# Edge stage of a graph network: split fp16 attributes, a bias pass, sums kept in PSUM

### What does this kernel compute?

```python
q, k, v = x_norm @ Wq.T + bq, x_norm @ Wk.T + bk, x_norm @ Wv.T + bv      # per node, 256
dk = silu(edge_attr @ Wdk.T + bdk)                                       # per edge, 64 -> 256
dv = silu(edge_attr @ Wdv.T + bdv)
attn = sum(q[dst] * k[src] * dk, axis=1)
attn = silu(attn) * cosine_cutoff(edge_weight)
msg = v[src] * dv * attn[:, None]
agg = segment_sum(msg, dst, num_segments=3125)
out = x + agg @ Wo.T + bo
```

### Which lines change?

Attributes are no longer used as float32. During the first aggregation VectorE takes their peak; during the second and third, each chunk takes four attribute pieces, which ScalarE and VectorE split into a high and a low fp16 part that the sync engine's queue writes to HBM (128 rows: 64 high and 64 low). In the edge stage an attribute tile is 128 rows of fp16, and dk and dv are the sum of three fp16 matmuls: by the high and the low part of the weights, and one of 128 rows for the bias. The attribute tiles get a ring of five groups. The scatter of a group accumulates into four PSUM rows, indexed by how far a step's window is from the group's first one; VectorE adds the first row into the sums, multiplied by a flag that says whether the window before was the same, and ScalarE copies the other three. The one-hot matrix is made by one VectorE comparison per group and scaled by one ScalarE pass per step; pairing takes two steps, the messages four steps, and the gate four scores in one instruction. The gathers' index copy is made once in five groups. The loops hold ten groups in place of two. The lines that these replace are in the listing above and are left out of the diff.

```diff
+            def split_attr(c):
+                for r in range(2):
+                    for b in range(2):
+                        at = c * (4 * SPLIT_COLS) + (attr_split * SPLIT_PIECES + 2 * r + b) * SPLIT_COLS
+                        sp.dma_start(attr_raw[:, b, :], io["attr_t"][:, bass.ds(at, SPLIT_COLS)]).then_inc(attr_in[b], 16)
+                    for b in range(2):
+                        sp.wait_ge(attr_rest, c * 4 + 2 * r + b + 1)
+                        sp.sem_inc(tick, 1)
+                        at = c * (4 * SPLIT_COLS) + (attr_split * SPLIT_PIECES + 2 * r + b) * SPLIT_COLS
+                        for part, (of, done) in enumerate(((attr_high, high_stored), (attr_low, low_stored))):
+                            for half in range(2):
+                                sp.dma_start(
+                                    io["attr_parts"][part * ATTR:(part + 1) * ATTR,
+                                                     bass.ds(at + half * (EDGES_P // 2), SPLIT_COLS)],
+                                    of[half * ATTR:(half + 1) * ATTR, b, :]).then_inc(done[b], 16)
             def move_chunk(c):
+                if attr_split is not None:
+                    split_attr(c)
...
+                    if attr_peak:
+                        for piece in range(PEAK_PIECES // CHUNKS):
+                            dve.wait_ge(attr_in[piece % 2], j * (16 * PEAK_PIECES // CHUNKS) + (
+                                par * (PEAK_PIECES // CHUNKS // 2) + piece // 2 + 1) * 16)
+                            nc.vector.tensor_reduce(
+                                keep["attr_peaks"][:, bass.ds(j * (2 * PEAK_PIECES // CHUNKS) + par * (
+                                    PEAK_PIECES // CHUNKS) + piece, 1)], keep["attr_slots"][:, piece % 2, :], AX.X,
+                                ALU.max, apply_absolute_value=True).then_inc(attr_seen, 1)
+                    if attr_split is not None:
+                        for r in range(2):
+                            for b in range(2):
+                                dve.wait_ge(low_stored[b], j * 128 + (2 * par + r) * 32 + 1)
+                                dve.wait_ge(attr_rounded, j * 8 + par * 4 + 2 * r + b + 1)
+                                nc.vector.scalar_tensor_tensor(
+                                    attr_low[:, b, :], attr_raw[:, b, :], keep["attr_scale"][:, 0:1], attr_high[:, b, :],
+                                    ALU.mult, ALU.subtract).then_inc(attr_rest, 1)
...
+            if attr_peak:
+                chain = Chain(dve, chain_sem)
+                dve.wait_ge(attr_seen, PEAK_PIECES)
+                chain(nc.vector.reduce_max(attr_scale.peak[:, :], keep["attr_peaks"], axis=AX.X))
+                nc.vector.nop().then_inc(attr_scale.peaked, 1)
+                attr_scale.on_vector(nc, dve, chain)
...
+        column = outer.sb("column", [1, EDGE_STEPS], I32)
+        packed = outer.sb("packed", [1, GROUPS // 2], I32)
+        same = outer.sb("same", [P, GROUPS])
+        total = outer.sb("total", [P, NODE_TILES + G - 1, D])
...
+        w_high = outer.sb("w_high", [P, 2 * D], F16)
+        w_low = outer.sb("w_low", [P, 2 * D], F16)
+        bias_parts = outer.sb("bias_parts", [P, 2 * D], F16)
+        bias_row = outer.sb("bias_row", [P, P], F16)
+        d_scale = outer.sb("d_scale", [P, 1])
...
+                for half in range(2):
+                    sp.dma_start(w[half * ATTR:(half + 1) * ATTR, :], io["w_dkv"][0:ATTR, :]).then_inc(weights, 16)
+                    sp.dma_start(bias[half:half + 1, :], io["w_dkv"][ATTR:ATTR + 1, :]).then_inc(weights, 16)
...
+            @block.gpsimd
+            def _(pool):
+                nc.gpsimd.memset(total[:, :, :], 0.0).then_inc(cleared, 1)
+            @block.tensor
+            def _(pe):
+                scale.on_tensor(nc, pe, keep["ident"][:, :])
...
+                own(nc.vector.tensor_scalar(w_high[:, :], w[:, :], w_scale[:, 0:1], None, ALU.mult))
+                own(nc.vector.scalar_tensor_tensor(w_low[:, :], w[:, :], w_scale[:, 0:1], w_high[:, :], ALU.mult,
+                                                   ALU.subtract))
...
+                own(nc.vector.scalar_tensor_tensor(bias_parts[0:2, :], bias_high[:, :], less[:, 0:1], bias[:, :], ALU.mult,
+                                                   ALU.add))
...
+            attr = sc.sb("attr", [P, RING * G, P], F16)
...
+            src_now = sc.sb("src_now", [P, 2, RING * G], I32)
             d_kv = sc.sb("d_kv", [P, U, 2 * D])
+            spot_hot = sc.sb("spot_hot", [P, 2, G // 2, P, 2], F16)
...
+            ps_m = sc.ps("ps_m", [P, G, D])
...
+                def step(g, m, at):
+                    if at is not None:
+                        sp.wait_ge(multiplied, g * G + (m + 1) * G)
                         sp.sem_inc(tick, 1)
...
+                        load_attr(m % RING, at)
...
+                nc.gpsimd.memset(zero[:, :], 0.0).then_inc(set_up, 1)
+                with pool.Fori(0, LOOPS) as i:
+                    for m in range(BODY):
+                        turn, first = divmod(m, RING)
+                        pool.wait_ge(messaged, i * BODY + m + 1)
                         pool.sem_inc(tick, 1)
...
+                        if first == 0:
+                            nc.gpsimd.tensor_copy(src_now[:, turn, :], src_row[
+                                :, bass.ds(i * (BODY * G) + m * G, RING * G)]).then_inc(sources, 1)
+                            pool.wait_ge(sources, i * 2 + turn + 1)
+                            pool.sem_inc(tick, 1)
+                        for k in range(G):
+                            step = first * G + k
                             nc.gpsimd.indirect_dma_start(
...
+                                kv[:, m % 2 * G + k, :], None, io["kv"],
+                                bass.IndirectOffsetOnAxis(ap=src_now[:, turn, step:step + 1], axis=0),
+                                bounds_check=NODES_P - 1).then_inc(gathered[m % 2 * G + k], 16)
...
+                def make(i, m, value):
+                    g = i * BODY
+                    base = window_of(value)
+                    pe.wait_ge(paired, g * 2 + 2 * m + 2)
                     pe.sem_inc(tick, 1)
...
+                    pe.wait_ge(picks, g + m + 1)
+                    pe.sem_inc(tick, 1)
+                    for k in range(G):
+                        at = base if k == 0 else nc.s_assert_within(
+                            base + steps_on(value, k), 0, NODE_TILES - 1,
+                            skip_runtime_bounds_check_because="the chip counted these windows itself")
+                        for part in range(2):
+                            last = nc.tensor.matmul(
+                                ps_q[:, k // 2, k % 2, :], pick[:, m % 2 * G + k, :],
+                                q_parts[:, bass.ds(at, 1), part, :].rearrange("p a f -> p (a f)"),
+                                start=(part == 0), stop=(part == 1))
+                        if k % 2:
+                            last.then_inc(q_picked, 1)
+                    turn, slot = divmod(m, RING)
+                    pe.wait_ge(attr_in[slot], i * (BODY // RING * 16 * G) + (turn + 1) * (16 * G))
+                    pe.sem_inc(tick, 1)
+                    for k in range(G):
+                        pe.wait_ge(activated, g * G + m * G + k + 1)
+                        pe.sem_inc(tick, 1)
+                        nc.tensor.matmul(ps_d[:, k, :], attr[:, slot * G + k, :], w_high[:, :], start=True, stop=False)
+                        nc.tensor.matmul(ps_d[:, k, :], attr[:, slot * G + k, :], w_low[:, :], start=False, stop=False)
+                        nc.tensor.matmul(ps_d[:, k, :], bias_row[:, :], bias_parts[:, :], start=False,
                                          stop=True).then_inc(multiplied, 1)
...
+                def scatter(g, m, value):
+                    pe.wait_ge(copied, g + m + 1)
...
+                    pe.wait_ge(messaged, g + m + 3)
...
+                    nc.tensor.matmul(ps_m[:, 2, 0:8], zero[:, 0:P], zero[:, 0:8], start=True, stop=True)
+                    for k in range(G):
+                        to = ps_m[:, 0, :] if k == 0 else ps_m[:, bass.ds(steps_on(value, k), 1), :].rearrange(
+                            "p a f -> p (a f)")
+                        pe.wait_ge(hots, g * G + m * G + k + 2 * G + 1)
...
+                        last = nc.tensor.matmul(to, hot[:, m % 2 * G + k, :], message[:, m % 2 * G + k, :],
+                                                start=(k == 0), stop=True, skip_group_check=True)
+                    last.then_inc(scattered, 1)
...
+                def activate(g, m, tiles):
+                    for k in tiles:
+                        act.wait_ge(messaged, g + m + 1)
...
+                        act.wait_ge(multiplied, g * G + m * G + k + 1)
+                        act.sem_inc(tick, 1)
+                        nc.scalar.activation(d_kv[:, m % 2 * G + k, :], ps_d[:, k, :], ACT.Silu,
```

(160 more changed lines are left out.)

412 lines of the change are left out of this document (182 added, 230 removed).

### What does the profiler show before the change?

One profiled execution on the slowest core, in us unless ns is written; L12 is line 12 of the kernel. 1 busy time (PEld: TensorE's weight loads), 2 busy tenths in 40 slices (PEclk: granted clock), 3 DMA queues, 4 the chain that ended last, 5 costly groups with the idle time before them and its releaser, 6 DMA issues. The chain is left out here.

```text
span 2388.7 us, 45231 instructions
## 1 busy us (share of the span) xinstructions
PE 1884.4 (79%) x8943; PEld 1129.6 (47%) x8944; DVE 1393.7 (58%) x3768; ACT 936.4 (39%) x2303; POOL 550.8 (23%) x627
## 2 busy tenths in 40 slices
PE   4766666995996599798577999899898999765984
PEld 2444443553554355454344555555555555442553
DVE  8766775005203500177676888888888888753006
ACT  2155654000100100032016777778777777611000
POOL 1000000000000100000106555556555565410001
PEclk7556667997998799899798999999999999978997
DMA  2000001655104300322335666666666666585614
GB/s 87 4 1 0 0 0 55 197 157 182 54 21 126 115 22 29 102 88 66 98 118 155 183 177 175 176 173 179 180 176 180 172 182 176 155 283 154 204 51 141
DMA packets 227814, 286.32 MB, mean 120 GB/s; under 512 B 23848, under 2 KB 192112, under 8 KB 227763
## 3 DMA queue, kind: packets, MB, share of 16 engines
q1 hardware_dynamic: 186499, 147.61, 20.4%
q0 software_dynamic: 41280, 138.31, 19.6%
HBM read 224.80 MB, written 61.02 MB: 120 GB/s over the span
## 5 line engine op out<-in xcount | busy, mean ns | idle before, releaser
L1498 PE MATMUL edge_ps_d<-edge_w,edge_attr 65*128 65x512 f32 x880 | 444.8, 629 | 84.8 <-DMA edge_attr<-attr_t 83.4
L1477 POOL DMA_INDIRECT edge_kv<-kv,edge_src_now x440 | 459.7, 1045 | 201.1 <-issue 105.3
L814 PE MATMUL agg_sums<-first_adj,agg_parts 128*128 x2400 | 418.4, 337 | 54.7 <-DVE agg_parts L768 54.7
L814 PEld LDWEIGHTS agg_sums<-first_adj,agg_parts 128*128 128x128 f16 x2400 | 236.1, 99 | 237.8 <-issue 73.4
L1498 PEld LDWEIGHTS edge_ps_d<-edge_w,edge_attr 65*128 65x128 f32 x880 | 158.3, 198 | 233.0 <-issue 229.6
L1606 DVE SCALAR_TENSOR_TENSOR edge_prod<-edge_ps_q,all_q_scale,edge_kv 128x256 f32<-128x256 f32 x440 | 202.8, 478 | 99.8 <-DMA edge_kv<-kv,edge_src_now 96.9
L1549 ACT ACTIVATE edge_d_kv<-edge_ps_d 128x512 f32<-128x512 f32 x440 | 233.9, 600 | 38.5 <-PE edge_ps_d L1498 37.4
L1524 PE MATMUL edge_ps_m<-edge_message,edge_hot 128*128 128x256 f32 x880 | 218.9, 393 | 5.3 <-DVE edge_message L1619 5.3
L1524 PEld LDWEIGHTS edge_ps_m<-edge_message,edge_hot 128*128 128x128 f32 x880 | 175.0, 199 | 82.1 <-issue 61.7
L621 ACT ACTIVATE first_adj<-build_part 128x1200 f32 x136 | 159.3, 1171 | 120.5 <-PE build_part L654 98.4
L1629 DVE TENSOR_TENSOR edge_total<-edge_total,edge_ps_m 128x256 f32 x440 | 181.0, 411 | 26.3 <-PE edge_ps_m L1524 25.0
(11 more groups left out here) (268 smaller groups left out, 1983.9 us busy)
## 6 DMA issues: line engine op xcount, KB each, us to landing
adj_copy<-first_adj SPq DMA_DIRECT2D x8, 2500.0 KB, 9.9
second_adj<-adj_copy SPq DMA_DIRECT2D x6, 2500.0 KB, 10.0
edge_attr<-attr_t SPq DMA_DIRECT2D x440, 32.5 KB
edge_dst_all<-dst_place SPq DMA_DIRECT2D x110, 128.0 KB, 4.0
agg_t<-agg_staged SPq DMA_DIRECT2D x64, 200.0 KB, 1.9
agg_raw<-x SPq DMA_DIRECT2D x75, 128.0 KB, 2.1
gcn_agg<-agg_t SPq DMA_DIRECT2D x75, 128.0 KB, 2.1
edge_kv<-kv,edge_src_now POOLq DMA_INDIRECT x440, 4.6
```

What stands on the lines that cost most here:

```text
L814: last = nc.tensor.matmul(ps[:, par, h, 0:CHUNK], parts[:, s, part, h * P:(h + 1) * P], adj[:, s, bass.ds((j * 2 + par) * CHUNK, CHUNK)], ...
L1477: nc.gpsimd.indirect_dma_start(kv[:, k, :], None, io["kv"], bass.IndirectOffsetOnAxis(ap=src_now[:, k:k + 1], axis=0), bounds_check=NODES_ ...
L1498: nc.tensor.matmul(ps_d[:, k % G, :], attr[:, k, :], w[:, :], start=True, stop=True).then_inc(multiplied, 1)
```

### What were the times without the change?

| what | value |
|---|---|
| median of three runs | 2385.84 us (2383.21 to 2388.03) |
| profiled execution | 2390.31 us, span 2388.7 us |
| busy over the span | PE 1884.4, DVE 1393.7, ACT 936.4, POOL 550.8 us |
| attribute matmuls, L1498 | 880, 629 ns each in mean |
| gathers, L1477 | 440, 1045 ns each on POOL, median 4.6 us from issue to landing |
| pairing L1606, score L1613, message L1619, add L1629 on DVE | 440 each, 478, 416, 474 and 411 ns |
| idle of DVE before the pairings | 99.8 us, most of it ended by the gather's DMA |
| hot matrix on ACT, L1569 and L1573 | 440 each, 390 and 478 ns |

### What did the forecast say?

The gather loop bounds the edge stage at 6.6 us a group, TensorE and ScalarE close behind, so 6.7 against 7.4: about 77 us saved, less about 12 and 8 added, net about -60: 2325 us, range 2240 to 2375.

### Faster or slower?

The edit cost 5.7% of the run time.

The changed kernel takes 2521.89 us (2519.39 to 2525.89), the kernel before 2386.82 us beside it: a ratio of 1.057, with a 95% interval of 1.0549 to 1.0591. It is 135 us slower, where 60 us faster had been forecast. The profiled execution's span is 2517.8 us, against 2388.7.

The account below looks back on a forecast made before the run.

Parts of the forecast that it names:

- the split of the attributes: Second and third aggregations: SP issues its loads and stores serially beside chunks of some 17 us of TensorE work; about 8 us added.
- the loop from the messages over four gathers to the last pairing: Edge stage: this loop through the gathers spans two groups and closes at TensorE's pace, 14.8 / 2 = 7.4 us a group.
- the step of the gathers or their landing: Edge stage: the change takes nothing off the gathers' 1.3 us step or their landing; landing grows a little.
- (8.8 + 4.4) / 2: Edge stage: the gather loop's two terms after the change, halved because it spans two groups: 6.6 us a group.
- The first: Edge stage: from the end of messages to the last pairing, about 9.6 us before the change and 8.8 after.
- the index copy: Edge stage, gathers: its absence saves about 0.8 us of the loop in four groups of five.
- The second: Edge stage: pairing, scores, adds and messages, some 5.2 us, shrink to about 4.4 us on VectorE.
- The forecast gain of 77 us: Edge stage: 110 groups, each 0.7 us shorter at 6.7 us in place of 7.4, save about 77 us.
- about 5.6 us of work a group: Edge stage: TensorE's busy time plus its address arithmetic, close behind the gather loop's 6.6 us.
- Setup and preparation: Before the edge loop: weight scale and split with its chain of small steps, and preparation, add about 12 us.
- The way named for a slower kernel: Edge stage: register arithmetic and the scatter's one PSUM buffer hold 7.4 us, setup costs 20 us: 2405 us; slower 0.07.

### Why was the prediction wrong?

- **The main cause: the split of the attributes was priced at 8 us and costs about 138.** The prediction saw that the sync engine issues the split's transfers serially beside chunks of some 17 us of TensorE work, but took them for hidden and entered 8 us for both aggregations. In the trace a chunk's split is two rounds, each of two loads, their landing, ScalarE, VectorE and eight stores, and takes 19.6 us, more than the 16.9 us of a whole chunk before. The sync engine also has the chunk's own stores, their landing and, in the third aggregation, the counts that TensorE waits for. The chunks went from 16.9 to 22.7 us and from 18.6 to 28.2 us. With the split left out the third aggregation ended 138.4 us earlier and the kernel took 2405.0 us in place of 2521.9. The step that failed is this overlap: the sync engine's list was never added up and set against the chunk, though the split alone put 20 transfers per chunk on it. The trace of the kernel before had the parts: 0.4 to 0.5 us per issue on this queue, 2.1 us from issue to landing of a 128 KB load, 0.5 to 0.6 us for a pass over 400 columns on ScalarE or VectorE. An estimate from these is 8 to 9 us for a round and 16 to 18 for two, as long as TensorE's whole chunk before anything else is issued.
- **The order of the lists was a cost of its own.** With the load of the relation counts moved ahead of the split, and nothing else changed, the kernel took 2482.4 us: 39.5 us less. TensorE's last matmuls of a chunk wait for these counts. With the split issued by GpSimd in place of the sync engine it took 2477.0 us: a round of the split took 10.2 us, and a chunk two rounds, 20.4 us, since ScalarE and VectorE emptied the chunk's PSUM only behind its split pieces; the other order wasn't tried. The stores of the sums took 1.9 us from issue to landing in every one of these kernels, and so did the split's stores of 52 KB when GpSimd issued them. The Trainium skill, "DMA: Bandwidth & Descriptors", section "Anatomy of one DMA — SWDGE (gpsimd) path", gives a fixed cost of about 2.0 us for a DMA issued by GpSimd, most of it until the write is confirmed. GpSimd's 1.9 us are close to it. The Trainium skill, same page, section "Rules for kernel authors", says that spreading DMAs over issuing engines does not help bandwidth and only saves issue time. That agrees with this case: GpSimd's rounds were no shorter (10.2 against 9.8 us), and only the other transfers of the sync engine's list came off the path.
- **The edge stage: right about the loop, wrong about its size.** The prediction said that the loop from the messages over four gathers to the last pairing sets the pace, spans two groups, and that the change takes nothing off the step of the gathers or their landing. That held: pairing waited 178.5 us for gathers in the changed kernel, and with buffers for five groups in place of two that wait vanished and the kernel took 32 us less. But the pace went from 7.42 to 7.20 us a group, not to 6.7. The sum was (8.8 + 4.4) / 2, and both terms were mis-sized. The first, from the end of messages to the last pairing, had been read as 9.6 us from one group and cut by 0.8; its mean fell from 10.06 to 9.55. Without the index copy the first gather starts 1.0 us after the messages in place of 1.33, so the copy gave 0.3 us and not 0.8. The second, from that pairing to the end of messages, had been read as 5.2 us and put at 4.4; its mean was 4.72 before and 4.86 after, so it didn't shrink. Four scores, the picks, the weights, the add and the messages still stand behind the last pairing on VectorE, and the one-hot comparison (0.41 us) joined them. A single group misleads here: in one that starts at 1604 us the second term took 5.5 us, as TensorE, which had stood idle for 1.1 us shortly before, ran matmuls at its lower clock level (0.63 in place of 0.38 us each, granted clock 0.50) and the scores waited for ScalarE behind it. From 1700 to 2100 us the granted clock was 0.99, so this is not what held the stage.
- **The forecast gain of 77 us came out as 15.** VectorE's busy time in 400 us of the stage fell from 342 to 284 us and ScalarE's from 313 to 258, but they weren't the bound. TensorE had been put at about 5.6 us of work a group besides its address arithmetic; it stayed busy for 363 of 400 us, 6.5 us a group. With five groups of buffers its own list set the pace, 6.63 us inside the loop and 6.88 with the loop's turns, so the forecast's 6.7 us wasn't reached even with the gather loop out of the way.
- **Setup and preparation** had been put at 12 us. Between the third aggregation and the first pairing 8.2 us were measured, and without the split the third aggregation ended 2.0 us later than before, so about 10 us. That part was right.
- **The way named for a slower kernel** (register arithmetic and the scatter's PSUM buffer hold the old pace, 2405 us) was not the one that happened. The pace was close to the old one for another reason, and the slowing came from stages outside the rebuilt one. Without the split the kernel still took 2405.0 us, 0.55% more than before; its edge stage was 23 us longer there than in the changed kernel, for a reason that stays open (last section). Without these 23 us it would have come to about 2382 us, by estimate, 5 us under the kernel before: the rebuilt edge stage was worth little even then.

### What carries over to other kernels?

Work that is moved under a stage "for free" has to fit into the shortest free list of that stage, and the list of the engine that issues its transfers is one of them. Add up that engine's issues and landings per iteration (here 19.6 us against 16.9 us of matmuls) before you count engine work, and put the transfer that the bound engine waits for ahead of the one that nobody waits for. Look at the order on the other engines too: an engine that does the moved work ahead of emptying PSUM can tie the stage to the moved work's pace. When a loop through a double buffer sets the pace, taking work off the engines in it moves the time only by what lies between the last arrival and the release; a deeper buffer moves it to the next bound. Read such a loop's terms as means over the stage, not from one group.

### What was not expected of the hardware?

**TensorE's clock made the wait dearer.** Over seven chunks of the third aggregation the granted clock was 1.00 in the kernel before and 0.82 in the changed one. In the changed kernel the relation counts' matmuls come right after 6.9 us of idle TensorE, and from 940 to 943 us, while they run, the granted clock is 0.50. In the kernel before, and then after:

```profile
L822 PE MATMUL agg_sums<-agg_counts,agg_vectors x32: 494/494/598, 839.7 to 970.7; 16*128 16x400 f32 x32
```

```profile
L924 PE MATMUL agg_sums<-agg_counts,agg_vectors x32: 868/870/1002, 911.8 to 1111.1; 16*128 16x400 f32 x32
```

The same instruction takes 494 ns at 2.4 GHz and 870 ns after the idle stretch, at 1.2 GHz; the four of a chunk take 3.0 us of its critical path in place of 1.6. In the kernel with the counts ahead of the split the median was 569 ns.

**The unrolled loop's turn cost 3 to 4 us in two builds.** The edge loop holds ten groups and goes back to its start nine times; each time is a turn. The edge stage took 793.7 us in the changed kernel and 791.1 with the counts moved, but 816.7 with the split on GpSimd and 817.0 without the split, with the same edge code. In the latter two, the nine intervals between messages across a turn are 9.6 to 13.2 us long, 10.3 and 11.3 in mean, against a median of 7.2 and 7.1 us; in the changed kernel they are 7.4 to 8.9, 8.0 in mean. The turns alone make 21 and 29 us of difference. The timeline of one in the kernel without the split:

```profile
1812.06 1.22 DVE L1840 TENSOR_TENSOR edge_message<-edge_kv,edge_d_kv 128x1024 f32<-128x1024 f32 x1
...
1817.13 1.29 DVE L1820 TENSOR_TENSOR edge_prod<-edge_ps_q,edge_kv 128x512 f32<-128x512 f32 x2 [3.85 <-issue]
...
1822.72 0.30 ACT L1749 ACTIVATE edge_attn<-edge_score,all_q_scale 128x4 f32<-128x4 f32 x1 [4.40 <-issue]
...
1823.98 1.22 DVE L1840 TENSOR_TENSOR edge_message<-edge_kv,edge_d_kv 128x1024 f32<-128x1024 f32 x1
```

VectorE stands 3.85 us and ScalarE 4.40 us with nothing to wait for that the profile shows. The page's part on DMA queues has the packets that fetch instructions, of the kernel after:

```profile
q14 instruction: 33, 0.27, 0.0%
```

and of the kernel without the split:

```profile
q14 instruction: 121, 0.99, 0.1%
```

The kernel with the split on GpSimd has 78. By their times, 58 and 102 packets of this queue fall between the first and the last pairing of the two slow builds, spread over all turns. In the changed kernel, with the counts moved and with five groups of buffers it is 12 or 13, none of them between the stage's first 75 and last 50 us. So instruction packets at the turns go with the stalls of VectorE and ScalarE. They don't go with every slow turn: with five groups of buffers the intervals across a turn are 8.5 to 10.4 us against 6.63 within the loop, TensorE stands up to 2.1 us idle in them, and no such packet falls between 1495 and 2135 us, where all nine turns lie. The Trainium skill, "Runtime: NRT & Kernel Launch", section "Instruction fetch mechanics", says that a taken branch to a page that isn't in the current window has to wait for a fetch; the idle stretches of the two slow builds fit that, but nothing tried here shows it. Why these two builds are struck wasn't tried either: they have other code ahead of the loop. They also ran on another chip than the kernels with the counts moved and with five groups of buffers, but the kernel before took 2390.1 us on the one chip and 2393.2 on the other. Because of these turns 138 us, read from the end of the third aggregation, is a better measure of the split than the 117 us between the medians.
